# A graph layer with experts: VectorE makes the low half of a weight piece one slot behind ScalarE's high half

## The edit

A second function gives the piece of a slot for VectorE alone. In passes 1 to 19 VectorE makes at each slot the low half of the piece before the one that ScalarE splits there (n - 1, and nothing for n = 0). At the end, where pieces 57, 58 and 59 have slots of their own, the lows of 56 and 57 are in slots 0 and 1 of pass 20, that of 58 in slot 2 of pass 21 and that of 59 in slot 0 of pass 22. ScalarE's slots, the loads and all semaphores stay.

```diff
             return SLOTS * (i - 1) + r
 
+        def low_piece(i, r):
+
+            if i == 20:
+                return (NPIECE - 4, NPIECE - 3, None)[r]
+            if i > 20:
+                return {(21, 2): NPIECE - 2, (22, 0): NPIECE - 1}.get((i, r))
+            n = slot_piece(i, r)
+            return n - 1 if n else None
+
         @block.sync
...
-                weight_low(slot_piece(i, 0))
+                weight_low(low_piece(i, 0))
...
-                weight_low(slot_piece(i, 1))
+                weight_low(low_piece(i, 1))
...
-                weight_low(slot_piece(i, 2))
+                weight_low(low_piece(i, 2))
```

## What the kernel has to compute

```python
# x: (3125, 256); src, dst: 53125 edges, sorted by dst
h = layernorm(x)
agg = segment_sum(h[src], dst, 3125)
deg = segment_sum(ones, dst, 3125)
x = x + h @ W_self + (agg / maximum(deg, 1)) @ W_neigh + b
xn = layernorm(x)
vals, idx = top_k(xn @ gate_w + gate_b, 2)
weights = softmax(vals)
hid = relu(einsum('bsh,ehf->bsef', xn, w1) + b1)     # 16 experts, 256 -> 512
y = einsum('bsef,efh->bseh', hid, w2) + b2           # 512 -> 256
x = x + layernorm(xn + sum(weights * chosen(y, idx))) * gamma + beta
```

## Where the time went without the edit

| what | value |
|---|---|
| median of 3 runs | 510.03 us (509.8 to 511.45) |
| the profiled execution's own time | 512.16 us |
| its span | 510.3 us |
| TensorE (PE) busy | 451.6 us, 88% |
| VectorE (DVE) busy | 420.1 us, 82% |
| ScalarE (ACT) busy | 371.9 us, 73% |
| GpSimd (POOL) busy | 301.3 us, 59% |
| high halves, line 1093, 60 of them | median 618 ns |
| low halves, line 1704, 60 of them | median 688 ns, 80.3 to 239.1 us |

### One profiled run, no edit

One profiled execution on the slowest core, in us unless ns is written; L12 is line 12 of the kernel. 1 busy time (PEld: TensorE's weight loads), 2 busy tenths in 40 slices (PEclk: granted clock), 3 DMA queues, 4 the chain that ended last, 5 costly groups with the idle time before them and its releaser, 6 DMA issues.

```text
span 510.3 us, 14597 instructions
## 1 busy us (share of the span) xinstructions
PE 451.6 (88%) x5191; PEld 394.0 (77%) x5191; DVE 420.1 (82%) x1059; ACT 371.9 (73%) x956; POOL 301.3 (59%) x479
## 2 busy tenths in 40 slices
PE   1899879999998999999964599999999999999891
PEld 0476559899897897889853489899899998997680
DVE  4997677888979989998778778898888798784787
ACT  1565748898888988987853198888888898888320
POOL 7778003654645645655513557777777787762486
PEclk9999889999999999999985599999999999999997
DMA  8210022444544444422130123333333333322955
GB/s 274 67 32 11 1 83 85 141 132 141 143 124 141 136 124 150 119 69 85 39 106 30 54 66 107 105 109 108 115 114 97 101 103 91 103 79 77 390 182 154
DMA packets 44764, 55.99 MB, mean 110 GB/s; under 512 B 5113, under 2 KB 37689, under 8 KB 44692
## 3 DMA queue, kind: packets, MB, share of 16 engines
q1 hardware_dynamic: 37875, 39.63, 25.2%
q0 software_dynamic: 5792, 14.54, 9.4%
q10 hardware_dynamic: 1025, 0.89, 0.7%
HBM read 39.03 MB, written 17.07 MB: 110 GB/s over the span
## 4 chain that ended last, share of the span: by engine, by line
PE 49%; DVE 14%; ACT 11%; DMA 9%; POOL 7%; issue 7%; SPq 1%; ACTq 1%; DVEq 1%; POOLq 0%
PE PS L1448 14%; PE PS L1462 13%; DMA xh_tab<-arena 7%; PE PS L1235 5%; PE PS L1320 4%; PE PS L1321 4%; PE PS L1268 2%; DVE W L1603 2%; PE PS L1433 2%; ACT W L1093 2%; ACT AGG L977 2%; DMA W<-in_L_gnn_W_neigh 2%; POOL W L946 1%; ACT W L1192 1%; ACT arena L1039 1%
## 5 line engine op out<-in xcount | busy, mean ns | idle before, releaser
L1320 PE MATMUL PS<-arena,AGG 125*128 125x257 f16 (+1 forms) x625 | 147.5, 274 | 0.0
L1321 PE MATMUL PS<-arena,AGG 125*128 125x256 f16 x625 | 146.8, 272 | 0.0
L977 ACT ACTIVATE AGG<-PS 125x500 f16<-125x500 f32 (+1 forms) x175 | 91.6, 540 | 19.0 <-PE PS L1268 17.4
L1448 PE MATMUL PS<-arena,AGG 128*128 128x128 f16 (+1 forms) x1584 | 88.0, 213 | 3.3 <-ACT arena L1141 1.6
L1462 PE MATMUL PS<-AGG,arena 128*128 128x256 f16 (+1 forms) x792 | 85.4, 273 | 0.2 <-issue 0.2
L861 POOL DMA_INDIRECT z_tab<-arena,meta_of x57 | 66.8, 1172 | 31.4 <-issue 20.1
L1448 PEld LDWEIGHTS PS<-arena,AGG 128*128 128x128 f16 x1584 | 80.8, 99 | 5.4 <-ACT arena L1141 2.3
L1603 DVE TENSOR_TENSOR W<-table,arena 128x1024 f16<-128x1024 f16 x119 | 81.7, 704 | 3.5 <-PE PS L1268 3.2
L855 POOL DMA_INDIRECT arena<-xh_tab,tok_of x57 | 65.9, 1156 | 21.9 <-issue 11.0
L1151 ACT ACTIVATE arena<-PS,arena 128x128 f32<-128x128 f32 (+1 forms) x264 | 70.4, 359 | 8.9 <-PE PS L1448 5.9
L1462 PEld LDWEIGHTS PS<-AGG,arena 128*128 128x128 f16 (+1 forms) x792 | 65.3, 101 | 8.0 <-issue 0.5
(11 more groups left out here) (298 smaller groups left out, 836.6 us busy)
## 6 DMA issues: line engine op xcount, KB each, us to landing
W<-in_L_ffn_w SPq DMA_DIRECT2D x60, 256.0 KB, 3.2
W<-z_tab SPq DMA_DIRECT2D x5, 1024.0 KB, 11.6
out<-AGG SPq DMA_DIRECT2D x25, 125.0 KB
xh_tab<-arena SPq DMA_DIRECT2D x25, 125.0 KB
out<-W SPq DMA_DIRECT2D x5, 448.0 KB
AGG<-out SPq DMA_DIRECT2D x6, 224.0 KB
W<-in_x SPq DMA_DIRECT2D x3, 384.0 KB, 5.4
W<-in_x SPq DMA_DIRECT2D x2, 512.0 KB, 7.2
```

What stands on the lines that cost most here:

```text
L977: a.activation(AT[j % 2][0:BT, :, QT * GD * s:QT * GD * s + n * GD].rearrange("p h (g l) -> p h g l", l=GD), (p_A0[s % 2] if j == 0 else p ...
L1320: t.matmul(p_agg[j % 2], AT[j % 2][0:rows, h, :], HW[0:rows, h, D:HS - 1], start=(h == 0), stop=False)
L1321: ins = t.matmul(p_agg[j % 2][:, 0:D], AT[j % 2][0:BT, h, :], HW[0:BT, h, 0:D], start=False, stop=(h == NB - 1))
L1448: ins = t.matmul(p_h[s % 2][:, c * P + h * w:c * P + (h + 1) * w], w1e[:, load % 2, wa, k, c * P:(c + 1) * P], xT[:, s % 2, xa, k, h * w:( ...
```

## Measured

Change in run time: -0.53%.

| | before | after |
|---|---|---|
| median | 510.76 us (6 runs, 509.8 to 512.36) | 507.97 us (6 runs, 507.25 to 508.95) |
| ratio of after to before, 95% interval | | 0.9947 [0.9926, 0.9967] |
| profiled execution's own time | 512.16 us | 508.95 us |
| its span | 510.3 us | 507.1 us |
| PE busy | 451.6 us | 451.2 us |

The change makes the kernel faster by half a per cent. The engines do the same work in the same time; what is gone is idle time.

What follows compares the result with a forecast made beforehand. The prediction took TensorE to set the gather loop's pace, with 6.0 us idle. Of at most 2.5 us of one-hot waits it took 1.5 us: 510.0 - 1.5 = 508.5 us, 80% range 506.9 to 510.4 us.

Steps and rivals of the forecast that it cites:

- its sum: Whole kernel: at most 2.5 us of one-hot waits, about three fifths (1.5 us) won; 510.0 - 1.5 = 508.5 us.
- TensorE's 6.0 us of idle time bound the gain: Gather loop, about 78 to 255 us: TensorE is busy 173.99 of 180 us; any gain must come from its 6.0 us idle.
- most of VectorE's 11.6 us of waits is slack: Gather loop: VectorE waits 11.6 us in 17 waits for high halves, but mostly it is ahead and only waits elsewhere.
- VectorE's stand near 151 us reaches TensorE: VectorE's 1.30 us wait at 150.79 leads to TensorE's 0.58 us one-hot wait at 155.08, which should close.
- at most 2.5 us were to be had: Gather loop: TensorE's waits for one-hots that VectorE made late, 1.7 + 0.8 = 2.5 us, are the most to win.
- three fifths of it would come: Gather loop: about three fifths of TensorE's 2.5 us of one-hot waits, 1.5 us, is taken as the gain.
- the cap: Gather loop: the upper limit of 2.5 us on the gain, from TensorE's waits for late one-hots.
- some of it would turn into new waits for ScalarE: Gather loop: the rest of the 2.5 us of one-hot waits turns into waits for ScalarE, as loaded as before.
- The way to the slower side: Gather loop: ScalarE's overwrites wait for later low halves, or evictions shift, costing TensorE about 1.8 us net: 511.8 us; slower 0.13.

## Review

### Why the prediction was right in time and sign, and where its sum was off

**The main cause.** VectorE no longer waits for ScalarE's high half of the same piece. These waits fall from 11.6 us to 1.0, TensorE's idle time in the gather loop (75 to 255 us) from 6.0 to 2.7 us, and 23 passes of the loop from 176.86 to 173.95 us. With the lag kept and only the wait put back the loop took 177.05 us and the kernel 510.94 us, where the kernel before took 509.87: without the missing wait there is no gain.

**That TensorE's 6.0 us of idle time bound the gain, and most of VectorE's 11.6 us of waits is slack: right.** 10.6 us of VectorE's waits went and 2.9 us of time. VectorE now stands 7.3 us for TensorE's aggregate, 1.6 us before.

**That VectorE's stand near 151 us reaches TensorE: right.** VectorE stood 1.30 and 0.66 us there, and TensorE then 0.58 us for a one-hot; this pass fell from 9.02 to 7.59 us. With the lag in this pass and pass 15 alone they took 7.98 and 7.78 us (9.02 and 9.06 before), but in pass 11, where the lag ended, VectorE stood 1.30 us and TensorE 1.17 us again. The loop gained 1.8 of the 2.9 us.

**That at most 2.5 us were to be had and three fifths of it would come: the term that was mis-sized.** The sum took 1.5 us; the loop gave 2.9 and the medians 2.8 (510.76 to 507.97). The error is the cap. I counted only TensorE's waits that the profile put down to one-hots (2.5 us) and called the 2.9 us put down to ScalarE's evictions untouched. They went too, and came back to 2.6 us with the wait put back, because they were waits for one-hots under another name. In all four the matmul that stood needed the third of its block's seven evictions, which had ended about 3 us before, and the one-hots that VectorE made 0.15 us ahead of it (made at 130.55, matmul at 130.70 us, and alike at the other three); the profile named ScalarE because a later eviction had ended in between. VectorE had stood 0.49 to 0.67 us for a high half just ahead of each. The cap should have been 5.4 us; the share of three fifths was a guess that came near, since 2.9 us is a little over half of it.

**That some of it would turn into new waits for ScalarE: right, and it cost more than the waits listed.** 1.2 us in 3 waits are new on TensorE, for ScalarE's copy of the transposed rows, which the matmul that scores the experts (the gate matmul) reads. The passes show more: four that took 7.28 us before take 2.6 us more in all. What was traced in them is a stand at the gate matmul in two (0.23 and 0.42 us) and one of about 0.14 us in each ahead of the next block's first matmul; the rest is not accounted for.

**The time itself.** 508.5 us was forecast and 507.97 measured. Part of that closeness is luck, since two deviations cancel in part: the gain was 1.3 us larger than the sum had it, and the kernel before, 510.03 us in the three runs on record then, has a median of 510.76 us over six.

**The way to the slower side, that ScalarE would wait for the low halves, which come a slot later: did not happen.** There is no such wait in the trace, nor with the low halves two slots behind. A lag of two took the last waits for high halves away and won nothing more: 508.53 us beside a kernel before of 509.87, ratio 0.9968 [0.9947, 0.999] against 0.9947 [0.9926, 0.9967] of one slot.

**What the prediction did not ask: why ScalarE was late.** In SyncE's queue the store of a block's normalised rows stood behind a weight load that waits for a high half. It started at 145.03 us and ScalarE, which overwrites the stored buffer, stood until 149.83 us, 1.32 us of it idle, with the next high half right behind. With the store issued ahead of that load, and no lag, ScalarE stood for the store nowhere (5.1 us before), VectorE's waits fell from 11.6 to 7.6 us, and the kernel took 507.71 us, ratio 0.9956 [0.9937, 0.9976]. The lag frees VectorE from that stand and does not remove it: ScalarE still stands 4.5 us there.

### What to carry to other kernels

When two engines work on the same item in the same slot, the later one takes over the stalls of the earlier one. One slot of lag took these waits from 11.6 to 1.0 us here, with four stages to hold the pieces; it has to be held to the end, since catching up in the middle brought the wait back. To size such a change, do not go by the name that the profile puts to a wait alone. Where an instruction waits for two counts, look up in the kernel which count it needs and find in the trace when each was reached. Then look at what stalls the earlier engine: a store behind a waiting load in one queue was worth nearly as much here.

### What the runs showed of the hardware

The time before the loop and its first pass vary by themselves, in kernels that are alike there. Over the six traces pass 0 begins between 68.81 and 70.85 us and lasts 6.96 to 9.60 us, though its work is the same. Where the length of pass 0 differs, the granted clock does; why the pass begins at different times was not traced. Busy time and clock of the stretches around its start, first of the kernel after, then of the one with the wait put back:

```profile
64.00:68.00 4.00, 1.62 (x14) 0.92 (x11) 3.73 (x10) 1.68 (x5) 0.00 (x0) 0.96 0.00 0
68.00:72.00 4.00, 3.39 (x21) 2.65 (x22) 2.61 (x6) 1.18 (x2) 0.00 (x0) 0.50 0.65 200
72.00:76.00 4.00, 4.00 (x32) 3.26 (x31) 1.39 (x2) 1.17 (x2) 0.00 (x0) 0.69 0.22 68
```

```profile
64.00:68.00 4.00, 1.77 (x14) 1.06 (x12) 3.73 (x10) 1.82 (x5) 0.00 (x0) 1.00 0.00 0
68.00:72.00 4.00, 3.24 (x36) 2.96 (x37) 3.40 (x7) 1.76 (x3) 0.00 (x0) 1.00 0.65 185
```

TensorE was busy 1.62 and 1.77 of the 4 us ahead, nearly alike; in one execution the granted clock then fell to 0.50, the level of 1.2 GHz, and pass 0 took 9.60 us, in the other it stayed at 1.00, 2.4 GHz, and pass 0 took 6.96 us. These 2.6 us are nearly as much as the change brings, so spans of two single traces could not have shown it; the time from the start of pass 1 to that of pass 24, in which the kernels before and after had a granted clock of 1.00 in every stretch of 15 us, did: 176.86 and 177.05 us with the wait, 173.95 without.

The Trainium skill, "TensorE: Matmul & The Clock Gate", section "Part 1: The HAM clock gate (the "warmup" mystery)", says that the gate follows how busy the engine has lately been and that the same kernel can meet it differently from run to run. The traces agree, as far as two kernels that are alike up to this point can show it: 0.50 and 1.00 after nearly equal stands.
